# A vision tower with a selective scan: last normalisation multiplied in PSUM and shifted on ScalarE, last token's sum kept in PSUM, stages at new places

## What was changed

The last normalisation in front of the convolution was two VectorE instructions, centred value times gain times inverse deviation into SBUF, and a shift from SBUF to SBUF. Now VectorE multiplies the centred value by the inverse deviation and leaves the product in PSUM (`side`), and ScalarE reads it there, applies gain and shift in one activation and writes `h2`. The last token's sum `y_last`, 16 values per partition, is written to the second side bank of PSUM and read from there, in place of an SBUF buffer. Most stages move by a few turns; the largest moves are `dsum` (51 to 57) and `d_last` (63 to 56), and the first half of the spectral chain lies between turns 69 and 75 instead of 68 and 78.

```diff
@@ -57,22 +57,22 @@
 
 
 
-EARLY = """yg:1 tail_U:0 tail_A:2 tail_dBu:3 tail_a:4 tail_ax:2 tail_x:2 tail_z:3 tail_y:9 yg_last:11 proj:13 x1:16
-    hx:13 hx_b:20""".split()
-PRE = """pads:20 turn:19 h_out:22 ln0_c:22 ln0_s:24 ln0_v:22 ln0_r:24 ln0_d:24 ln0_x:21 ln2_c:26 ln2_s:28 ln2_v:30
-    ln2_r:29 ln2_d:30 ln2_a:30 res0:33 res0_t:32 res0_g:33 res1:36 res1_t:35 res1_g:36 cv0_a:38 cv0_b:39
-    cv0_t:40 cv0_u:39 cv1_a:43 cv1_b:43 cv1_t:43 cv1_u:42 v0:45 v0_abs:46 v1:48 v1_abs:47 v_exp:48 v0_rnd:46
-    v0_err:45 v0_log:45 v0_sum:45 v0_du:45 bc0:48 bc0_out:48 v1_rnd:46 v1_err:45 v1_log:48 v1_sum:48
-    v1_du:48 bc1:52 bc1_out:50 dsum:51 d_last:63""".split()
-LATE = """ln3_c:63 ln3_s:64 ln3_v:66 ln3_r:66 ln3_d:66 f0_a:68 f0_b:68 f0_out:70 dft0:72 dft0_out:73 mix0:75
-    mix0_out:76 fc20:78 fc20_out:77 f1_a:78 f1_b:78 f1_out:77 dft1:80 dft1_out:81 mix1:82 mix1_out:84
-    fc21:84 fc21_out:85 idft:85 hA:88 ln4_c:88 ln4_s:89 ln4_v:89 ln4_r:89 ln4_d:90 logits:92 logits_out:91
-    hid0:93 hid0_out:94 route0:96 hid1:94 hid1_out:95 route1:96 hid2:94 hid2_out:95 route2:96 hid3:96
-    hid3_out:95 route3:96 gelu0:95 pair_exp:97 route4:96 route5:96 comb0:100 comb0_out:99 comb1:100
-    comb1_out:102 pick0:100 gate0:102 pick1:100 gate1:104 pick2:106 gate2:107 pick3:109 gate3:108 acc0_a:110
-    acc0_b:113 fin0:113 hid4:117 hid4_out:118 hid5:119 hid5_out:121 hid6:120 hid6_out:121 hid7:122
-    hid7_out:123 gelu1:129 pick4:126 gate4:129 pick5:132 gate5:130 pick6:134 gate6:133 pick7:135 gate7:135
-    acc1_a:139 acc1_b:142 fin1:143 out_turn:143 out_out:143""".split()
+EARLY = """yg:3 tail_U:0 tail_A:3 tail_dBu:4 tail_a:5 tail_ax:2 tail_x:2 tail_z:3 tail_y:11 yg_last:11 proj:13 x1:18
+    hx:13 hx_b:21""".split()
+PRE = """pads:19 turn:19 h_out:22 ln0_c:22 ln0_s:23 ln0_v:23 ln0_r:25 ln0_d:24 ln0_x:22 ln2_c:27 ln2_s:28 ln2_v:28
+    ln2_r:30 ln2_d:28 ln2_a:31 res0:32 res0_t:32 res0_g:32 res1:35 res1_t:35 res1_g:35 cv0_a:37 cv0_b:37
+    cv0_t:39 cv0_u:38 cv1_a:40 cv1_b:40 cv1_t:41 cv1_u:40 v0:43 v0_abs:44 v1:47 v1_abs:48 v_exp:48 v0_rnd:46
+    v0_err:46 v0_log:46 v0_sum:46 v0_du:46 bc0:48 bc0_out:48 v1_rnd:46 v1_err:47 v1_log:47 v1_sum:48
+    v1_du:48 bc1:50 bc1_out:49 dsum:57 d_last:56""".split()
+LATE = """ln3_c:63 ln3_s:64 ln3_v:66 ln3_r:65 ln3_d:65 f0_a:69 f0_b:69 f0_out:69 dft0:71 dft0_out:72 mix0:72
+    mix0_out:72 fc20:72 fc20_out:73 f1_a:74 f1_b:74 f1_out:75 dft1:77 dft1_out:78 mix1:79 mix1_out:80
+    fc21:84 fc21_out:83 idft:85 hA:86 ln4_c:87 ln4_s:88 ln4_v:88 ln4_r:88 ln4_d:87 logits:90 logits_out:89
+    hid0:91 hid0_out:91 route0:96 hid1:93 hid1_out:94 route1:96 hid2:95 hid2_out:96 route2:96 hid3:96
+    hid3_out:96 route3:96 gelu0:97 pair_exp:99 route4:96 route5:96 comb0:100 comb0_out:101 comb1:100
+    comb1_out:102 pick0:100 gate0:101 pick1:100 gate1:102 pick2:100 gate2:105 pick3:108 gate3:108 acc0_a:112
+    acc0_b:112 fin0:113 hid4:113 hid4_out:118 hid5:119 hid5_out:121 hid6:121 hid6_out:123 hid7:123
+    hid7_out:123 gelu1:127 pick4:126 gate4:127 pick5:128 gate5:127 pick6:128 gate6:130 pick7:135 gate7:135
+    acc1_a:139 acc1_b:143 fin1:143 out_turn:143 out_out:143""".split()
 TURNS = [(name, int(turn)) for name, turn in (entry.split(":") for entry in EARLY + PRE + LATE)]
 EARLY, PRE, LATE = ([entry.split(":")[0] for entry in stages] for stages in (EARLY, PRE, LATE))
 STAGES = EARLY + PRE + LATE
@@ -165,13 +165,11 @@
         a_last = sb("a_last", [128, DST, BI])
         dBu_last = sb("dBu_last", [128, DST, BI])
 
-        y_last = sb("y_last", [128, BI])
         yg = sb("yg", [128, T])
         x1 = sb("x1", [128, TH])
         hx = sb("hx", [128, TH])
         ln = sb("ln", [128, 3 * TH])
         ln_c, ln_sq, ln_r = (ln[:, k * TH:(k + 1) * TH] for k in range(3))
-        ln_y = ln_sq
         outT = ln[0:L, 0:2 * BANK].rearrange("p (e h c) -> p e h c", e=HI, h=2)
         bias, bias_rest = ln[0:96, 0:BANK], ln[0:64, TH:TH + BANK]
 
@@ -232,6 +230,7 @@
         psDU, psX, psY, side = ps[:, 0:2, :], ps[:, 2:4, :], ps[:, 4:6, :], ps[:, 6:8, :]
 
         psY4 = psY.rearrange("p b (q c) -> p (b q) c", c=QM)
+        y_last = side[:, 1, 0:BI]
 
         def two(t2d, c=Q):
             return t2d.rearrange("p (b c) -> p b c", c=c)
@@ -634,6 +633,14 @@
             ln("ln3", "post", 0, 1)
             ln("ln4", "post", 1, 0)
 
+            def mln_out(b, p):
+                act.wait_ge(s["pre_scaled"], b + 1)
+                act.activation(h2[:, :, DCONV - 1:].rearrange("p (b e) l -> p b e l", b=2),
+                               side[:, :, 0:Q].rearrange("p b (e l) -> p b e l", l=L), ACT.Identity,
+                               scale=w("mln_g"), bias=w("mln_b")).then_inc(s["pre_done"], 1)
+
+            work["ln2_a"] = mln_out
+
             def h_out(b, p):
                 act.wait_ge(s["h_turned"], b + 1)
                 if not isinstance(b, int) or b >= 2:
@@ -886,15 +893,9 @@
             def mln_scale(b, p):
                 dve.wait_ge(s["pre_rstd"], b * 3 + 3)
                 dve.wait_ge(s["pre_copied"], b * 2 + 2)
-                dve.scalar_tensor_tensor(two(ln_y[:, :]), two(ln_c[:, :]), w("mln_g"), side[:, :, 0:Q], ALU.mult, ALU.mult)\
-                    .then_inc(s["pre_scaled"], 1)
-
-            def mln_shift(b, p):
-                dve.wait_ge(s["pre_scaled"], b + 1)
-                dve.tensor_scalar(h2[:, :, DCONV - 1:], img(ln_y[:, :]), w("mln_b"), None, ALU.add)\
-                    .then_inc(s["pre_done"], 1)
-
-            work |= dict(ln0_d=first_ln, ln2_d=mln_scale, ln2_a=mln_shift)
+                dve.tensor_tensor(side[:, :, 0:Q], two(ln_c[:, :]), side[:, :, 0:Q], ALU.mult).then_inc(s["pre_scaled"], 1)
+
+            work |= dict(ln0_d=first_ln, ln2_d=mln_scale)
 
             def late_ln(name, idx, to):
                 def scale(b, p):
```

## The program it belongs to

```python
h = tok(x, W, b); h = concatenate([cls_tok, h])               # 128 x 65 x 64
h = h + attn(layernorm(h)); h = h + moe(layernorm(h))

def attn(x):
    h = ln(ln(x, ln1_g, ln1_b), mln_g, mln_b)                 # the second ln is the one that changes place
    xm, res = split(h @ w_in)
    xc = silu(causal_conv(xm, conv_w) + conv_b)               # 4 taps over the tokens
    dt, Bm, Cm = split(xc @ w_xproj)
    delta = softplus(dt @ w_dt + b_dt)
    y = selective_scan(xc, delta, A, Bm, Cm, D)               # 48 states
    x = x + (y * silu(res)) @ w_out
    f = relu(ln(x, ln2_g, ln2_b) @ fc1_w * bn1_s + bn1_b)
    ... rfft over the tokens, complex product with Wr, Wi, relu, irfft ...
    return x + ff @ fc2_w * bn2_s + bn2_b
```

## Where the time went without the edit

| | before |
|---|---|
| time, median of 3 | 2110.61 us |
| profiled execution, its own time | 2112.12 us |
| its span | 2110.3 us |
| VectorE (DVE) busy | 1700.2 us (81%) |
| GpSimd (POOL) busy | 1673.5 us (79%) |
| TensorE (PE) busy | 1414.9 us (67%) |
| ScalarE (ACT) busy | 1392.2 us (66%) |
| mean granted TensorE clock | 0.739 |
| DMA queue 1, share of 16 engines | 35.9% |

### Profiler output for the unedited kernel

One profiled execution on the slowest core, in us unless ns is written; L12 is line 12 of the kernel. 1 busy time (PEld: TensorE's weight loads), 2 busy tenths in 40 slices (PEclk: granted clock), 3 DMA queues, 4 the chain that ended last, 5 costly groups with the idle time before them and its releaser, 6 DMA issues.

```text
span 2110.3 us, 32543 instructions
## 1 busy us (share of the span) xinstructions
PE 1414.9 (67%) x11694; PEld 666.6 (32%) x11694; DVE 1700.2 (81%) x1339; ACT 1392.2 (66%) x1809; POOL 1673.5 (79%) x789
## 2 busy tenths in 40 slices
PE   5374667586766667586675767666775866676765
PEld 3141124242333324242242424333242422133243
DVE  2588988888988897888988898888988889888802
ACT  3485557786586766776677775867667865667623
POOL 0489998977989797997889788897889979987810
PEclk8585558786797777786787867967687877577765
DMA  1734533434424442443423343244333533332100
GB/s 71 183 78 122 135 88 76 114 92 102 101 68 120 101 114 60 116 107 92 112 63 109 93 112 97 62 120 99 86 100 105 123 82 87 82 80 63 46 1 6
DMA packets 66846, 193.32 MB, mean 92 GB/s; under 512 B 14448, under 2 KB 22640, under 8 KB 66416
## 3 DMA queue, kind: packets, MB, share of 16 engines
q1 hardware_dynamic: 66672, 191.09, 35.9%
HBM read 172.96 MB, written 13.84 MB: 89 GB/s over the span
## 4 chain that ended last, share of the span: by engine, by line
PE 29%; DVE 23%; POOL 18%; ACT 14%; issue 14%; DMA 1%; DVEq 0%; POOLq 0%; SPq 0%; ACTq 0%
PE ps L1089 29%; DVE xs L1063 11%; POOL wz L563 9%; POOL m L570 6%; DVE ps L1054 5%; ACT m L816 3%; ACT a L807 2%; ACT L615 1%; DVE ps L1063 1%; ACT ln L617 1%; POOL room L381 1%; POOL room L377 1%; POOL a_last L544 1%; POOL room L372 1%; DVE room L894 1%
## 5 line engine op out<-in xcount | busy, mean ns | idle before, releaser
L563 POOL TENSOR_TENSOR wz<-xs,Ct 128x1024 f32<-128x1024 f32 x336 | 731.6, 2177 | 229.4 <-DVE xs L1063 204.0
L570 POOL TENSOR_TENSOR m<-m,wz 128x1024 f32<-128x1024 f32 x336 | 807.6, 2404 | 34.7 <-ACT m L816 4.5
L1063 DVE TENSOR_TENSOR_SCAN xs<-a,ps 128x1024 f32<-128x1024 f32 x336 | 767.6, 2284 | 71.8 <-ACT a L807 41.1
L816 ACT ACTIVATE m<-dsum_t,eps_col,Ahalf 128x1024 f32<-128x1024 f32 x384 | 474.6, 1236 | 294.5 <-PE ps L1089 287.2
L1054 DVE TENSOR_TENSOR ps<-ps,Bt 128x1024 f32<-128x1024 f32 x384 | 472.9, 1232 | 56.3 <-PE ps L1089 36.7
L807 ACT ACTIVATE a<-delta_t,Aneg 128x1008 f32<-128x1008 f32 x384 | 431.0, 1122 | 9.8 <-DMA delta_t<-delta_scratch 9.6
L1089 PE MATMUL ps<-m,pack 128*32 128x256 f32 x3072 | 315.2, 500 | 122.8 <-POOL m L570 113.2
L1089 PE MATMUL ps<-wz,pack 128*32 128x256 f32 x2688 | 283.0, 503 | 76.7 <-POOL wz L563 76.7
L1089 PE MATMUL ps<-du,pack 32*128 32x512 f32 x512 | 193.7, 841 | 143.3 <-DVE ps L1054 115.1
L1089 PE MATMUL ps<-room,pack 128*32 128x260 f32 (+5 forms) x1050 | 226.1, 525 | 74.9 <-DVE room L894 30.0
L1089 PEld LDWEIGHTS ps<-m,pack 128*32 128x32 f32 x3072 | 82.6, 127 | 316.5 <-POOL m L570 190.9
(11 more groups left out here) (190 smaller groups left out, 1571.5 us busy)
## 6 DMA issues: line engine op xcount, KB each, us to landing
delta_t<-delta_scratch SPq DMA_DIRECT2D x128, 520.0 KB, 4.7
dsum_t<-dsum_scratch SPq DMA_DIRECT2D x128, 520.0 KB, 6.3
Bt<-bc_scratch SPq DMA_DIRECT2D x24, 520.0 KB, 7.9
Ct<-bc_scratch SPq DMA_DIRECT2D x24, 520.0 KB, 7.9
room<-x_dram SPq DMA_DIRECT2D x16, 512.0 KB, 6.4
delta_scratch<-room SPq DMA_DIRECT2D x8, 520.0 KB, 3.9
dsum_scratch<-room SPq DMA_DIRECT2D x8, 520.0 KB, 3.1
bc_scratch<-room SPq DMA_DIRECT2D x8, 390.0 KB, 3.0
```

The source lines that it names most:

```text
L563: pool.tensor_tensor(img(wz[:, p, :], GRID), img(xs[:, p, :], GRID), head(Ct[:, ip, n % NG, :]), ALU.mult).then_inc(s["w_done"], 1)
L570: pool.tensor_tensor(m[:, n % 3, :], m[:, n % 3, :], wz[:, p, :], ALU.mult)\
L816: act.activation(img(m[:, n % 3, :], GRID), head(dsum_t[:, g % 2, :]), ACT.Tanh, scale=Ahalf[:, n:n + 1], bias=eps_col[:, 3:4]).then_inc(s ...
L1063: dve.tensor_tensor_scan(to, a[:, p, :, :].rearrange("p e l -> p (e l)"), flat(psX), 0.0, ALU.mult, ALU.add).then_inc(s["x_done"], 1)
```

## A guess before measuring

VectorE and GpSimd were taken to set the pace in turn. 2.5 us in each of 7 overlapped blocks, 17.5 us, less about 0.2 us in the first, led to a forecast of 2092 us, between 2072 and 2110.

## Measured

New time over old: 0.9959, so close to no change.

The changed kernel takes 2105.06 us (median of 10 runs, 2099.12 to 2105.95) against 2111.35 us for the kernel before (median of 10, 2107.92 to 2120.28). The ratio of the runs is 0.9959, with a 95% interval of 0.9947 to 0.9972: faster by 0.41%, which is 8.7 us of 2111.35, where 18.6 us were forecast. A ratio given here is not the quotient of the two medians, which is 0.9970 (6.3 us) in this case; the two agree within the interval.

A forecast was written before the change was run, and what follows sets the result against it.

The forecast's parts named there:

- The sum: Over the whole kernel: 2.5 us saved in each of 7 overlapped blocks, 17.5 us, less about 0.2 us in the first.
- What bounds the loop: Steady blocks of about 247 us: VectorE (busy 211.5 us) and GpSimd (210.4 us) take turns in setting the pace.
- VectorE's shift as a price: Last normalisation: without VectorE's 2.42 us shift, some 2.2 us a block of GpSimd's 2.56 us wait should go.
- ScalarE's pass as free: Last normalisation: a 0.68 us ScalarE pass replaces the shift; first residual matmuls start about 1.7 us earlier.
- The last token's multiply: Last token: multiply falls from 1.08 to about 0.3 us with one operand in PSUM; 0.3 us a block counted.
- The new places as neutral: Moved stages, the uncertain part: packed first half of the spectral chain counted as 0 ± 2 us a block.
- Leaving the scan of the steps' sum out of the account: This scan moves behind GpSimd's softplus; GpSimd was busy at the old place, so nothing was counted.
- The routing wait that was to stay: Routing: the stages stay in one heap, so GpSimd's 14.31 us wait there stays.
- The strongest rival: Packed spectral stages hold TensorE; ScalarE's tanh buffers return 4 us later a block, about 2121 us; chance of slower 0.12.

## Review

### Why the prediction was right in direction and wrong in size

The forecast was 2092 us, 18.6 us faster; the kernel became 8.7 us faster (ratio 0.9959, 0.9947 to 0.9972), under half of it.

**The main cause.** Taking the shift off VectorE is worth 14 us: with the shift left out and nothing on ScalarE the kernel took 0.9934 of its time before at the old places (all stages at the turns of before), and 0.9932 at the new ones. ScalarE's pass, the activation that now applies gain and shift, takes part of that back: 0.5% to 0.65% at the old places, where the new code alone measured 0.9999 (and 0.9982 without the last token's part), with intervals apart from that of the kernel without the shift. At the new places it takes about 0.27%, where the changed kernel measured 0.9959. What is left, 14 us less some 6, is the measured 8.7 us. The 0.27% is the difference of two ratios whose intervals overlap (0.9909 to 0.9955 and 0.9947 to 0.9972), so it is the least certain of these numbers; the quotients of the medians (0.9922 and 0.9970) make it 0.5%.

**The sum.** The forecast's terms, 2.5 us in 7 blocks less 0.2 us, make 17.3 us; the 18.6 us that it gives are 1.3 us more than its own terms. The rest of the shortfall is the pass, some 6 us, the last token's 2.1 us that are not seen, and 1.4 us of the shift.

**What bounds the loop: right.** The prediction said that VectorE and GpSimd take turns in setting the pace, that GpSimd stops where VectorE has side work, and that its 2.56 us wait behind the last normalisation would shrink. It shrank to 1.15 us in the changed kernel, and to 0.50 us with the new code at the old places. GpSimd's busy time did not move (1673.5 and 1673.8 us), so the 29.9 us that VectorE lost were worth only what they took from GpSimd's idle time.

**VectorE's shift as a price: nearly right, in one block too many.** The forecast had 2.2 us in each of 7 blocks, 15.4 us; leaving the shift out gave 14 us, and in its trace 2.0 us in each of the six middle blocks and nothing in the first overlapped one. There the shift had taken 0.49 us, as where it ran alone, against 2.42 us beside GpSimd's products. The Trainium skill, in "SBUF — State Buffer", section "SBUF: two separate sides", says that GpSimd and a VectorE instruction in its two-port mode take a shared pair of ports in turn, each for a whole instruction. The trace agrees with these 0.49 and 2.42 us.

**ScalarE's pass as free: the step that failed.** The forecast set the pass (0.68 us, measured 0.77) against the start of the residual matmuls only, and booked 2.2 of the 2.56 us of wait as gain. But ScalarE works in order. The pass stands between the decay of one step and the tanh and decay of the next: with it these decays came 4.86 us apart, without it 4.19 us at the old places and 4.18 us at the new ones. At the old places the next scan then waited for its decay. Of the 2.0 us that the scan had gained by step 10, 1.4 us were left at step 22 with the pass, in the mean of six blocks, and 2.0 us without it; at the new places the pass cost some 0.2 us by that step. That accounts for some 4 and 1 us of the 10 to 14 and 6 us by which the ratios differ. How the pass costs the rest is open. A lower TensorE clock may be part of it: at the old places the mean granted clock was 0.734 and 0.735 in ten executions each with the pass, 0.740 in eight without it, and 0.738 in the kernel before. No run separates the two. The Trainium skill, in "Perfetto Trace Analysis", section "Optimizing Scalar/DVE Operations", says that giving work to ScalarE may make sense when VectorE is saturated; here it did, by 8.7 us (ratio 0.9959), but that is less than half of what the forecast expected, as ScalarE's own order fed the same scan.

**The last token's multiply: right in its duration, wrong in its value.** It was to fall from 1.08 to about 0.3 us, and fell to 0.19 us. The 0.3 us a block booked for it are not seen: the new code at the old places measured 0.9999 with this part and 0.9982 without it.

**The new places as neutral: right only for one kind of code.** Without a shift they change nothing clear of noise (0.9934 and 0.9932). With the shift on VectorE they cost 0.56%: product and shift then stand ahead of the next step's input multiply and scan, and GpSimd waits 3.90 us there. With the shift on ScalarE they bring 0.4% (0.2% against the 0.9982 measured without the last token's part). Whether they do so by softening the pass is not shown: the ratios suggest it, the quotients of the medians do not. That gain comes with the early and preparing stages: with all later stages at their old turns the kernel measured 0.9944, no worse than the change. Which single turn among the early ones does it was not tried. Leaving the scan of the steps' sum out of the account fits the trace, and no run tests it alone. VectorE no longer waits 3.86 us for GpSimd ahead of it, but the next scan waits for GpSimd instead, and GpSimd's busy time is the same.

**The routing wait that was to stay: wrong, at no cost.** It fell by about 3 us a block in the trace, and the time did not follow: over two blocks the routing wait lost 5.8 us, while the waits at the block's start and in the spectral part grew by 10 us. With all later stages at their old turns the wait was back at 14.49 and 13.48 us, and the kernel was no slower for it (0.9944).

**The strongest rival: did not come.** The prediction's way to 2121 us was TensorE held in the packed spectral stages. The kernel became faster, and with those stages at their old turns it measured 0.9971, not faster than the 0.9959 of the change. GpSimd's waits in the spectral part did grow, from 8.0 to 13.1 us over two blocks, but with the old turns such a wait stood a few steps later instead.

### What to carry to other kernels

When an instruction moves from a saturated engine to another, price both ends: the wait that goes at the one, and what the new instruction delays in the other's order of work, above all if that feeds the same next step. Measure the price of the instruction by leaving it out altogether; here that gave the bound (14 us) at once, and the difference to the real move is the cost of the new home. And don't add up the parts of a change whose order of work is tuned to its code: here code and places measured 0.9999 and 1.0056 apart, and 0.9959 together.

### What the runs showed of the hardware

That VectorE and GpSimd hold each other up shows once more at the scan of the steps' sum, from SBUF to SBUF. It took 3.45 us where GpSimd was at work when it started, and 2.33 us where it started 0.1 us ahead of the product; that product then took 4.20 us. Before the change (first two rows) it met the second product, after it (last two) the first:

```profile
1379.88 3.45 DVE L956 TENSOR_TENSOR_SCAN room<-room,not_last 128x1040 f32<-128x1040 f32 x1 [3.86 <-POOL room L381]
...
1381.10 4.36 POOL L570 TENSOR_TENSOR m<-m,wz 128x1024 f32<-128x1024 f32 x1
```

```profile
1385.58 2.33 DVE L957 TENSOR_TENSOR_SCAN room<-room,not_last 128x1040 f32<-128x1040 f32 x1
...
1385.68 4.20 POOL L562 TENSOR_TENSOR wz<-xs,Ct 128x1024 f32<-128x1024 f32 x1
```

These products of GpSimd take 2.2 to 2.4 us otherwise. So the two groups of products exchange their surplus (731.6 and 807.6 us before, 744.0 and 795.3 us after), and their sum stays at 1539 us.

A lead that other engines have won can be lost while TensorE is at its lower clock. In the profiled execution of the kernel with the shift left out, the 2.0 us of lead stood until scan step 24 in each middle block and had shrunk to nothing or 0.4 us at step 26. In the steady block that begins at 1285 us TensorE lost its full clock some 7 us earlier than in the kernel before (this kernel first, then before; each row is a stretch of 4 us, the clock is the third number from the end):

```profile
1403.00:1407.00 4.00, 3.37 (x22) 1.02 (x20) 3.82 (x3) 3.99 (x6) 3.92 (x3) 0.53 0.02 6
1407.00:1411.00 4.00, 4.00 (x18) 3.49 (x16) 3.79 (x5) 1.74 (x3) 3.44 (x2) 0.50 0.50 127
```

```profile
1403.00:1407.00 4.00, 2.65 (x34) 1.31 (x34) 3.17 (x3) 3.97 (x6) 3.92 (x3) 1.00 0.00 0
1407.00:1411.00 4.00, 2.90 (x19) 2.14 (x19) 3.78 (x4) 4.00 (x7) 3.92 (x3) 0.95 0.02 6
```

A clock of 0.50 is 1.2 GHz, 1.00 is 2.4 GHz. The spectral stages then ran at the low level, ScalarE's read at 1411 us waited 2.47 us for TensorE (0.22 us in the kernel before), and VectorE's scan waited 4.28 us for ScalarE (2.13 us before):

```profile
1423.55 2.29 DVE L1063 TENSOR_TENSOR_SCAN xs<-a,ps 128x1024 f32<-128x1024 f32 x1 [4.28 <-ACT a L807]
```

That execution took 2110.38 us; the other seven of the same kernel took 2095.64 to 2104.34 us, so what it lost is not what the kernel loses as a rule. Ten executions of the new code at the old places point the same way, without showing which is cause and which effect: 2105.48 us at a mean granted clock of 0.742, 2123.15 us at 0.728. Whether the ScalarE pass costs a part of its time through this clock was not separated.
